# One-core adaLN, attention and expert block: 16-bit reset gate with 16-bit state halves, projections moved into the recurrence, attention reordered

## What was changed

The reset gate takes the same float16 form as the update gate: `u_rz` holds both gates' recurrent weights, scaled and split into two float16 parts, so both gates together are 24 float16 products in a step. The state is kept in float32 in two alternating slots (`h64`, scaled by 64), and its float16 high and low parts are kept for eight steps. VectorE now makes them: per half a weighed candidate (`zc`), the high part, the full state and the low part. TensorE's order follows the halves: products from the high part of half 0, then of half 1, then of the low parts, and the candidate's products run half of the input by half. The recurrent weights of both gates are loaded ahead of the input weights.

Queries, values and keys of the last four steps are projected from the stored float16 parts while the next four steps run: three float16 products of 256 columns in every step, behind the gate products. ScalarE writes them to `qvk`, in four-step blocks. The rounding and splitting of all states, and the projections in attention, are gone; twelve products for the last four steps remain behind the recurrence.

In attention the scores run two groups ahead, the row maximum enters the exponential as a bias and the row sum comes from the same instruction, the residual is written in place in `rows`, and its transposes run one group later, behind the next group's weighing of values, and are copied straight to `x1T`. The groups 1 to 5 are written out in place of a loop.

```diff
+            sp.dma_start(u_raw, u_v[:, :, 0:H_GATE * D]).then_inc(s_urz_raw, 16)
             sp.dma_start(stage[:, 0], xT_v[:, :, 0:GCOLS]).then_inc(s_first, 16)
...
+            def keep_qvk(g, parity):
+
+                act.wait_ge(s_qvk, g + 1)
+                act.activation(four_steps(g), by_sequence(banks[6 + parity][:]), ACT.Copy,
+                               scale=wq_scale[:, 1:2]).then_inc(s_qvks, 1)
...
+                    act.wait_ge(s_rgate, t * KC + (m + 1) - KC)
+                    act.activation(reset[:, m, :], gate_steps(R_GATE, parity, m)[:, sl], ACT.Sigmoid,
+                                   scale=rz_scale[:, 1:2]).then_inc(s_r, 1)
...
-                act.activation(probs[:], scores[:], ACT.Exp, scale=float(HD) ** -0.5).then_inc(s_probs, 1)
+                wait_again(act, s_pt, g)
+                for j in range(TG):
+                    tile = bass.ds(g * TG + j, 1)
+                    last = act.activation(probs[:, j], scores[:, j], ACT.Exp, bias=row_bias[:, tile],
+                                          scale=float(HD) ** -0.5, accum_out=row_sum[:, tile])
+                last.then_inc(s_probs, 1)
...
+            def state_low(t, s, k):
+
+                dve.wait_ge(s_h, t * KC + (k + 1))
+                dve.tensor_tensor(h_low[:, k, s], state(s + 1)[:, k], h_high[:, k, s], ALU.subtract).then_inc(s_h_low, 1)
...
-                h_old = hT[:, :, bass.ds(t * B, B)]
-                h_new = hT[:, :, bass.ds(t * B + B, B)]
                 for k in range(KC):
                     dve.wait_ge(s_r, t * KC + (k + 1) - KC)
-                    dve.tensor_tensor(rh[:, k, :], reset[:, k, :], h_old[:, k, :], ALU.mult).then_inc(s_rh, 1)
+                    dve.scalar_tensor_tensor(rh[:, k, :], reset[:, k, :], 1.0 / STATE_SCALE, state(s)[:, k, :],
+                                             ALU.mult, ALU.mult).then_inc(s_rh, 1)
...
+                dve.scalar_tensor_tensor(kept[:], update[:], 1.0, state(s), ALU.subtract, ALU.mult)
+
+                def weighed(k):
+                    dve.wait_ge(s_cand, t * KC + (k + 1))
+                    dve.scalar_tensor_tensor(zc[:, k, :], cand[:, k, :], STATE_SCALE, update[:, k, :], ALU.mult,
+                                             ALU.mult).then_inc(s_zc, 1)
+
+                def high(k):
+                    dve.wait_ge(s_zc, t * KC + (k + 1) - KC)
+                    dve.tensor_tensor(h_high[:, k, s], zc[:, k, :], kept[:, k, :], ALU.subtract).then_inc(s_h_high, 1)
+
+                def full(k):
+                    dve.tensor_tensor(state(s + 1)[:, k], zc[:, k, :], kept[:, k, :], ALU.subtract).then_inc(s_h, 1)
+
+                weighed(0)
+                high(0)
+                weighed(1)
+                full(0)
+                high(1)
+                full(1)
                 for k in range(KC):
-                    dve.wait_ge(s_cand, t * KC + (KC + k + 1))
-                    dve.tensor_tensor(zc[:, k, :], update[:, k, :], cand[:, k, :], ALU.mult).then_inc(s_zc, 1)
-                    dve.wait_ge(s_zc, t * KC + (k + 1) - KC)
-                    dve.tensor_tensor(h_new[:, k, :], zc[:, k, :], kept[:, k, :], ALU.subtract).then_inc(s_h, 1)
...
+                four = bass.ds(g * TG, TG)
+                dve.tensor_reduce(row_max[:, four], scores[:], AX_X, ALU.max).then_inc(s_max, 1)
                 dve.wait_ge(s_max, g + 1)
-                dve.tensor_tensor(scores[:], scores[:], row_max[:].unsqueeze(2).to_broadcast([P, TG, P]),
-                                  ALU.subtract).then_inc(s_shift, 1)
-
...
+                dve.tensor_scalar(row_bias[:, four], row_max[:, four], -float(HD) ** -0.5, None,
+                                  ALU.mult).then_inc(s_shift, 1)
...
+                return pe.matmul(gate_steps(H_GATE, parity, m)[:, sl], u_cand[:, k, m * P:(m + 1) * P], rh[:, k, :],
+                                 start=False, stop=(k == KC - 1), skip_group_check=True)
+
+            def gate_product(gate, parity, sl, m, k, part, state_part, sl_old):
...
+                return pe.matmul(gate_steps(gate, parity, m)[:, sl],
+                                 u_rz[:, part, k, gate * D + m * P:gate * D + (m + 1) * P], state_part[:, k, sl_old],
                                  start=False, stop=False, skip_group_check=True)
+
+            def qvk_terms(bank, at, block, parity):
+
+                terms = [(k, part, state_part) for part, state_part in ((0, h_high), (0, h_low), (1, h_high))
+                         for k in range(KC)]
+                for n, (k, part, state_part) in enumerate(terms):
+                    own = state_part[:, k, parity * GS:(parity + 1) * GS].rearrange("p s b -> p (s b)")
+                    yield (bank[:, at:at + GS * B], wqvk_parts[:, part, k, block * 2 * HD:(block + 1) * 2 * HD], own,
+                           n == 0, n == len(terms) - 1)
...
             def scan_eight(i, last_round, first=0):
                 for s in range(first, 2 * GS):
                     t = i * (2 * GS) + s
                     parity, sl = s // GS, s % GS
-                    h = [hT[:, k, bass.ds(t * B, B)] for k in range(KC)]
                     for k in range(KC):
-                        pe.wait_ge(s_h, t * KC + (k + 1))
+                        pe.wait_ge(s_h_high, t * KC + (k + 1) - KC)
+                        for gate, m in ((R_GATE, 0), (Z_GATE, 0), (Z_GATE, 1), (R_GATE, 1)):
+                            if k == 0 and (gate, m) == (R_GATE, 1):
+                                pe.wait_ge(s_cand, t * KC)
+                            for part in range(2):
+                                gate_product(gate, parity, sl, m, k, part, h_high, (s - 1) % (2 * GS))
+                    for k in range(KC):
+                        pe.wait_ge(s_h_low, t * KC + (k + 1) - KC)
                         for m in range(KC):
-                            if k == 0 and m == 1:
-                                pe.wait_ge(s_cand, t * KC + KC)
-                            last = gate_product(R_GATE, parity, sl, m, k, h[k])
+                            last = gate_product(R_GATE, parity, sl, m, k, 0, h_low, (s - 1) % (2 * GS))
                             if k == KC - 1:
                                 last.then_inc(s_rgate, 1)
-                    pe.wait_ge(s_h_high, t + 1)
-                    for part in range(2):
-                        for m in range(KC):
-                            for k in range(KC):
-                                update_product(parity, sl, m, k, part, h_high)
-                    pe.wait_ge(s_h_low, t + 1)
                     for m in range(KC):
                         for k in range(KC):
-                            last = update_product(parity, sl, m, k, 0, h_low)
+                            last = gate_product(Z_GATE, parity, sl, m, k, 0, h_low, (s - 1) % (2 * GS))
                     last.then_inc(s_zgate, 1)
+                    if not (first and parity == 0):
+                        if sl == 0:
+                            bank = banks[7 - parity]
+                            own_terms = itertools.chain(qvk_terms(bank, 0, 0, 1 - parity),
+                                                        qvk_terms(bank, GS * B, 1, 1 - parity))
+                        if first and sl < 2:
+                            pe.wait_ge(s_wq_parts, sl + 1)
+                        last = issue_qvk(own_terms, QVK_FILL)
+                        if sl == GS - 1:
+                            last.then_inc(s_qvk, 1)
                     more = not (last_round and parity == 1)
                     begun = sl - (first if parity == 0 else 0)
...
-                                pe.wait_ge(s_rh, t * KC + (k + 1) - KC)
-                            last = gate_product(H_GATE, parity, sl, m, k, rh[:, k, :])
-                        last.then_inc(s_cgate, 1)
+                    for k in range(KC):
+                        pe.wait_ge(s_rh, t * KC + (k + 1) - KC)
+                        for m in range(KC):
+                            if k == 0 and m == 1:
+                                pe.wait_ge(s_r, t * KC)
+                            last = candidate_product(parity, sl, m, k)
+                            if k == KC - 1:
+                                last.then_inc(s_cgate, 1)
                     issue(pieces, FILL - FILL_FRONT + (SPLITS if first and parity == 0 else 0))
...
             def attend(g, behind=True):
 
                 weigh_values(g)
-                score(g + 1)
+                if behind:
+                    transpose_x1(g - 1)
+                transpose_probs(g + 1)
                 transpose_values(g + 1)
+                score(g + 2)
+                project_out(g)
                 if behind:
                     route(g - 1)
-                project_out(g)
-                project_qv(g + 2)
-                transpose_probs(g + 1, g if behind else None)
-                project_k(g + 2)
-                transpose_x1(g)
...
+
+            pe.wait_ge(s_h_low, T * KC)
```

(98 more changed lines are left out.)

480 lines of the change are left out of this document (205 added, 275 removed).

## The program it belongs to

```python
def step(h, xs):                       # 64 steps, h is (64, 256)
    z = sigmoid(xzt + h @ U_z + vz)
    r = sigmoid(xrt + h @ U_r + vr)
    hh = tanh(xht + (r * h) @ U + vh)
    h_new = (1.0 - z) * h + z * hh
    return (h_new, h_new)
...
Q, K, V = h @ W_q, h @ W_k, h @ W_v    # (64, 64, 64) each
attn = softmax(where(causal, Q @ K^T * scale, -inf))
x = x + (attn @ V) @ W_o
...
router = softmax(c @ W_router + b)     # c = x * softmax_over_batch(cond . x / 16)
x = x + sum over the top 2 of 8 of router_e * (c @ W_e + b_e)
```

## Where the time went without the edit

| | |
|---|---|
| median of 3 runs | 510.12 us (509.8 to 510.78) |
| profiled execution, own time | 510.56 us |
| its span | 508.7 us |
| TensorE busy | 495.9 us, 97% of the span |
| VectorE busy | 342.7 us, 67% |
| ScalarE busy | 205.5 us, 40% |
| GpSimd busy | 47.7 us, 9% |
| chain that ended last | TensorE 94%; VectorE 2%; GpSimd 2% |

### Its profile

How to read it: one execution, slowest core, us unless ns; L and a number is a source line. 1 busy time by engine, 2 the same in 40 slices (tenths; PEclk the granted TensorE clock), 3 DMA queues, 4 the chain that set the end, 5 groups by cost and what they waited for, 6 DMA issues and landing times.

```text
span 508.7 us, 11988 instructions
## 1 busy us (share of the span) xinstructions
PE 495.9 (97%) x3767; PEld 436.6 (86%) x3767; DVE 342.7 (67%) x1027; ACT 205.5 (40%) x619; POOL 47.7 (9%) x78
## 2 busy tenths in 40 slices
PE   9999999999999999999999999987999999999996
PEld 5999999999999999986888988765888888888885
DVE  4677666667666766665776773797666766676665
ACT  4566666666666666554444342320111111111110
POOL 3000000000000000000010020233111111111110
PEclk9999999999999999999999999997999999999999
DMA  7461000101010000102000000000000000000000
GB/s 268 137 214 43 24 28 13 41 21 41 21 41 21 21 21 0 32 3 84 0 1 0 0 0 1 0 23 32 22 32 21 21 21 21 31 21 21 21 21 30
DMA packets 18501, 17.93 MB, mean 35 GB/s; under 512 B 2344, under 2 KB 17968, under 8 KB 18480
## 3 DMA queue, kind: packets, MB, share of 16 engines
q1 hardware_dynamic: 18480, 17.66, 10.7%
HBM read 13.33 MB, written 4.19 MB: 34 GB/s over the span
## 4 chain that ended last, share of the span: by engine, by line
PE 94%; DVE 2%; POOL 2%; ACT 1%; issue 1%; DVEq 0%; POOLq 0%; ACTq 0%
PE bank L1421 33%; PE bank L1178 22%; PE bank L1174 14%; PE bank L1296 5%; PE bank L1183 5%; PE bank L1369 3%; PE bank L1132 2%; PE bank L1359 1%; PE bank L1339 1%; POOL xl L465 1%; PE bank L1315 1%; PE bank L1238 1%; PE bank L1434 1%; PE bank L1350 1%; PE bank L1351 1%; PE bank L1331 1%
## 5 line engine op out<-in xcount | busy, mean ns | idle before, releaser
L1421 PE MATMUL bank<-we_hi,xh 128*128 128x512 f32 x256 | 103.4, 404 | 4.5 <-POOL xl L465 4.2
L1421 PE MATMUL bank<-we_lo,xh 128*128 128x512 f32 x256 | 102.2, 399 | 0.0
L1421 PE MATMUL bank<-we_hi,xl 128*128 128x512 f32 x256 | 102.0, 398 | 0.0
L1079 DVE SCALAR_TENSOR_TENSOR acc_b<-bank,coef,acc_b 128x256 f32<-128x256 f32 x120 | 56.8, 477 | 37.5 <-ACT acc_b L660 37.5
L1178 PE MATMUL bank<-rh,u 128*128 128x64 f32 x504 | 67.4, 277 | 0.2 <-DVE rh L864 0.2
L1178 PEld LDWEIGHTS bank<-rh,u 128*128 128x128 f32 x504 | 61.1, 190 | 2.9 <-DVE rh L864 0.4
L1178 PE MATMUL bank<-hT,u 128*128 (+1 forms) x504 | 63.1, 268 | 0.0
L1421 PEld LDWEIGHTS bank<-we_hi,xh 128*128 128x128 f32 x256 | 48.7, 190 | 16.7 <-POOL xl L465 4.6
L660 ACT COPY acc_b<-bank 128x256 f32<-128x256 f32 x32 | 11.7, 373 | 125.9 <-PE bank L1434 125.9
L1178 PEld LDWEIGHTS bank<-hT,u 128*128 128x128 f32 x504 | 62.0, 192 | 0.4
L1421 PEld LDWEIGHTS bank<-we_hi,xl 128*128 128x128 f32 x256 | 48.7, 190 | 11.8
(11 more groups left out here) (177 smaller groups left out, 771.5 us busy)
## 6 DMA issues: line engine op xcount, KB each, us to landing
stage<-in_xT SPq DMA_DIRECT2D x16, 256.0 KB, 2.5
rows<-in_x SPq DMA_DIRECT2D x4, 1024.0 KB, 6.8
out<-acc_a SPq DMA_DIRECT2D x32, 128.0 KB, 1.7
we_stage<-in_weT SPq DMA_DIRECT2D x8, 256.0 KB, 2.8
rows<-in_c SPq DMA_DIRECT2D x1, 768.0 KB, 4.3
u<-in_u SPq DMA_DIRECT2D x3, 256.0 KB, 6.3
rows<-in_w SPq DMA_DIRECT2D x2, 384.0 KB, 5.7
wqvk<-in_wqvk SPq DMA_DIRECT2D x1, 192.0 KB, 6.6
```

Of the source, the lines that this page charges most:

```text
L1079: dve.scalar_tensor_tensor(odd_sum, pair[:, D:2 * D], coef[:, bass.ds(j * E + 2 * q + 1, 1)], odd_sum, ALU.mult, ALU.add).then_inc(s_pair_ ...
L1421: last = pe.matmul(banks[pair_banks[p][q]][:], x[:, p, k, :], w[:, k, cols], start=(n == 0), stop=(n == KC * SPLITS - 1))
```

## Timing with the edit

Change in run time: -3.3%.

| | before | after |
|---|---|---|
| median | 510.26 us | 493.09 us (492.01 to 494.9) |
| ratio | | 0.9667, 95% interval 0.9641 to 0.9693 |
| span of the profiled execution | 508.7 us | 491.5 us |
| TensorE busy | 495.9 us, 97% | 467.9 us, 95% |
| VectorE busy | 342.7 us, 67% | 326.2 us, 66% |

A forecast was written before the change was run, and what follows sets the result against it. The prediction took TensorE to bound both changed stages, with a longer chain through the state in the recurrence. 510 - 20 (attention) + 13 (recurrence) + 1.5 (front) gave about 504.5 us, range 492 to 517.

The forecast's parts named there:

- Attention, forecast 20 us gained: Attention: two projections of 1.69 us leave each group, pitch 9.66 to near 6.5 us; 18 us, plus 2 at the start.
- The recurrence, forecast 13 us lost: Recurrence: the chain through the state grows, a step goes from 3.41 to 3.62 us; 63 steps lose about 13 us.
- the main term: Recurrence, VectorE: last low part ends about 1.14 us after the weighing begins, where the state was ready after 0.58 us.
- The first term: Recurrence, VectorE: the high part of half 0 stands ahead of weighing half 1, about 0.2 us.
- The third term: Recurrence, TensorE: the shorter products win back about 0.5 us a step.
- The strongest way to a slower kernel: Recurrence: longer chain costs 3.8 us a step, also through a lower clock; loses 24 us, ends at 516; slower: 0.27.
- TensorE bounds both stages: Recurrence and attention: TensorE is hardly ever idle in either and bounds both; its work stays near 3.4 us a step.
- The front, forecast 1.5 us lost: Start of the kernel: more weights are loaded ahead of the first step, 1.5 us lost.

## Afterwards

### Why the prediction was wrong

**The main cause.** The kernel is 17.2 us faster because the twelve projection products of 512 columns, 3.38 us in each attention group on a TensorE that was full, left attention and run as small float16 products in the recurrence, where TensorE waits for other engines. The pitch of a group fell from 9.65 to 6.41 us. With ten of the twelve small products of every four steps left out, the recurrence's step stayed at 3.40 us and the kernel at 494.3 us: the moved work costs nothing there. With twelve products of 512 columns put back into six of the eight groups, the pitch went up to 9.07 us at 0.23 us a product (an estimated 9.77 us at the old 0.28 us), and the kernel to 508.9 us: the new order of attention is worth nothing without their leaving. But it is needed to cash the gain in: the old order with ten of twelve products left out stopped at a pitch of 7.91 us, held by a chain of transposes, copies, softmax and the residual through three engines, and took 499.3 us.

**Attention, forecast 20 us gained: right.** From the last candidate to the end of the kernel it is 280.9 us before and 259.7 us after, 21.2 us gained. The forecast let two projections of 1.69 us leave each group and expected a pitch of 6.5 us; 6.41 us were measured. The start of the stage gained the 2 us that were forecast (2.07).

**The recurrence, forecast 13 us lost: this step failed.** It lost 0.5 us. The forecast made the step grow from 3.41 to 3.62 us, because VectorE's way from the candidate to the new state gets longer; the step took 3.40 us. The direction of each term was right, and the main term was mis-sized. An ordinary step of the kernel before, in the timelines of TensorE, of VectorE and of ScalarE:

```profile
109.52 1.10 PE L1178 MATMUL bank<-rh,u 128*128 128x64 f32 x8
...
112.65 0.36 PE L1174 MATMUL bank<-seq_hi,w_hi 128*128 x1
112.92 1.11 PE L1178 MATMUL bank<-rh,u 128*128 128x64 f32 x8
```

```profile
110.98 0.22 DVE L871 TENSOR_TENSOR zc<-update,cand 128x64 f32<-128x64 f32 x1
111.34 0.23 DVE L873 TENSOR_TENSOR hT<-zc,kept 128x64 f32 x1
```

```profile
112.28 0.45 ACT L585 ACTIVATE reset<-bank 128x64 f32<-128x64 f32 x2
```

Candidate to candidate, this step beside the one of the kernel after that the result shows:

| us | before | after | forecast change | change |
|---|---|---|---|---|
| candidate start to the weighing of half 1 | 1.46 | 1.58 | +0.2 | +0.12 |
| weighing to the last state operation's end | 0.59 | 0.90 | +0.56 | +0.31 |
| from there to the reset gate on ScalarE | 0.71 | 0.29 | -0.5 | -0.42 |
| reset gate to the candidate | 0.64 | 0.63 | 0 | -0.01 |
| sum | 3.40 | 3.40 | +0.26, taken as +0.21 | 0.00 |

The term that failed is the second. The forecast gave a dependent VectorE operation 0.36 us after its source, as the loop of the kernel before shows. That price belonged to operands addressed by a register. With slots at constant addresses a dependent operation starts 0.26 to 0.27 us behind its source, and independent ones 0.14 us apart, where the forecast took 0.20 us; so this piece takes 0.90 us and not 1.14 us. The first term has another cause than the one given. An operation of half 0 stood between the two weighings before as well, and this piece even got shorter, from 0.51 to 0.40 us. But the candidate's products now run by halves of the input, so ScalarE takes the first candidate half 0.92 us after their start and not 0.69 us.

The third term came out near its size, but for another reason than the one given. The forecast credited shorter products with 0.5 us. In the kernel before the second half of the state was written at 111.57 and its first products started at 111.86, 0.29 us later, behind the products of the first half; in the kernel after the products of the last low part start 0.06 us behind it. So about 0.24 of the 0.42 us is an end of waiting for a turn, and about 0.18 us is shorter products. In other words, VectorE's way to the state had about 0.24 us of slack before, and the change used it up.

The strongest way to a slower kernel that was named, 3.8 us a step with a lower granted clock, did not come about either: the step took 3.40 us, and the granted clock was 1.00 in the stretch from 35 to 220 us in both kernels, as the two rows below show in their third column from the end.

**"TensorE bounds both stages": half wrong.** In the stretch from 35 to 220 us the windows show the stretch's length, then the busy time of TensorE and of its weight loads. Before, TensorE looks full:

```profile
35.00:220.00 185.00, 184.82 (x2007) 180.16 (x2007) 126.75 (x483) 116.82 (x390) 0.00 (x0) 1.00 0.09 27
```

Yet writing out VectorE's loops, which makes its slots constants and leaves TensorE's program untouched, shortened the step of the kernel before from 3.41 to 3.31 us and the kernel to 504.7 us. The gap that TensorE waited for there is the one from the reset gate on ScalarE to VectorE's `rh`, 0.36 us in the loop and 0.26 us written out; the like gap ahead of the new state had slack. A matmul's record can cover such a wait. In the step above the filler at 112.65 is recorded with 0.36 us, and the candidate products start 0.27 us after it; with the loops written out the same filler is recorded with 0.36 us too, and they start 0.20 us after it. So a busy share of 100% was no proof. But 0.1 us a step was all that TensorE had waited: at 3.31 us its own order holds the step.

The Trainium skill, page "Perfetto Trace Analysis", section "Identifying the Most-Contended Engine", says that the matmul busy share is not a good measure of how close a kernel is to the limit of TensorE, and names the busy share of the weight loads as one to use instead. The trace agrees: the matmuls were busy for 184.82 of 185.00 us, while the weight loads were busy for 180.16 us, which leaves 4.84 us. Writing out the loops gained 5.84 us in 211.25 us, so about 5.1 us in such a stretch (an estimate from the two runs), which is near it; no run shows that the two are the same waits. In the kernel after the matmuls leave 185.00 - 181.01 = 3.99 us:

```profile
35.00:220.00 185.00, 181.01 (x2389) 166.60 (x2388) 129.08 (x633) 98.98 (x338) 0.00 (x0) 1.00 0.09 28
```

There two ways nearly tie. With the low part taken one step older, so that TensorE doesn't wait for it, the step fell to 3.345 us (489.1 us in all); with two of TensorE's nine filler products a step left out it stayed at 3.40 us (492.8 us); with both it was 3.28 us (487.1 us). So VectorE's way to the low part sets 3.40 us, and TensorE's order is 0.05 us behind it. This is where the gain of the float16 reset gate went: its products got shorter, but the state has to be split before the last of them can start, and sixteen products of both gates stand ahead of these.

The Trainium skill, page "FP8 and Floating Point Precision", section "TensorE Precision Notes", says that a true FP32 product takes four passes through the array. The trace agrees that they are dear: four of them took 0.84 us before, 0.21 us each, and twelve float16 products of the same shape 0.40 us, 0.033 us each. That is a ratio of six and not of four, and the measurement decides.

**The front, forecast 1.5 us lost: too small.** The candidate of step 1 starts 3.47 us later. Timeline of TensorE before, the last input products of the first group:

```profile
12.73 1.12 PE L1238 MATMUL bank<-seq_hi,w_lo 128*128 128x256 f32 x8
```

The same of after, with the spreading product between them:

```profile
14.60 1.12 PE L1251 MATMUL bank<-seq_hi,w_lo 128*128 128x256 f32 x8
16.86 0.46 PE L1285 MATMUL bank<-ident,wq_range 128*128 128x128 f32 x2 [1.15 <-DVE wq_range L812]
```

The last input products of the first group start 14.60 - 12.73 = 1.87 us later; the recurrent weights of two gates are loaded and reduced ahead of them, and this reason is read from the order of the program and not tested. The rest is mostly a wait that the forecast didn't see: the product at 16.86 that spreads the range of the projection weights stands ahead of the reset gate's input products, and waits for VectorE, here its timeline with the split of the recurrent weights (14.97) and the range of the projection weights (16.17):

```profile
14.97 1.28 DVE L803 SCALAR_TENSOR_TENSOR u_rz<-rows,rz_scale,u_rz 128x1024 f16<-128x1024 f32 x1
16.17 0.55 DVE L812 TENSOR_REDUCE wq_range<-wqvk 128x1 f32<-128x384 f32 x1
```

The second of them stands behind the split, which has 1024 columns now and takes 1.28 us. The reset gate's input products start 17.08 - 14.60 = 2.48 us behind the products at 14.60, and before 13.69 - 12.73 = 0.96 us behind those at 12.73, which is 1.52 us more: 1.15 us of waiting for VectorE, and the spreading product itself with its start. No run took this wait away; its price is read from the trace.

**The sum.** 20 us gained, 13 and 1.5 us lost gave 5.5 us; 21.2 us gained, 0.5 and 3.5 us lost are the measured 17.2 us. Against the forecast the recurrence came out 12.5 us better and attention 1.2 us, and the front 2.0 us worse.

### What to carry to other kernels

Work that is independent of a recurrence can cost nothing where the step is bound by a chain through several engines: here moving it out of a stage in which its engine is full gained nearly its whole time there (3.24 of 3.38 us a group), once the chains of that stage were cut short enough to follow. Before pricing a chain, take the gaps from the code form that it will have, and look how long its result lies ready before its turn: that much growth is free. A busy share of 100% on TensorE doesn't prove that it never waits: look for a start that comes later after the one before it than in a like place, and at what a shorter gap on another engine would do. And when a shorter gap helps, look which of its places the step had waited for.

### What the runs showed of the hardware

Operands at register-held addresses made VectorE's dependent operations slower. In the loop of the kernel before `hT` started 0.36 to 0.37 us behind `zc`, and `rh` as much behind the reset gate; with the loops written out, and in the last, written-out steps of the kernel before, both took 0.26 us. The kernel after keeps the loop but has its state at constant addresses, and its gap from `zc` to the high part is 0.26 us as well, which points to the address and not to the loop. Writing the loops out was worth 5.8 us in 62 steps (211.25 against 205.41 us). By the timelines the gap ahead of `rh` earned the 0.1 us of ordinary steps, since `hT` had slack; no run changed one of the two alone.

The sigmoid of the reset gate on ScalarE took 0.31 us for 128x64 values in the kernel after, where its scale comes from a tile, and 0.22 us before, without one. So the step got nothing from the shorter gap to `rh`: from the start of the reset gate to that of `rh` is 0.35 us after and 0.36 us before. No run separates the scale from the rest of the change.

Products of 512 columns, of operands rounded to the type that the trace calls fp32r, took 0.28 us each where the moving operand was read in runs of eight elements, and 0.23 us where it was contiguous. The two also differ in operands and place, so this is an observation and no test.
